# Graph layers on one core: counting row sums with 32-wide weights in four quarters of TensorE, two totals at a time

## What was changed

`DEG` is used as four quarters of 32 partitions. `count_unit` sends each of a unit's four tiles to a quarter of its own, with a window of `picker` 32 wide. `count_total` becomes `count_totals`: every second row it counts two rows' totals, four matmuls in four quarters, and it comes after the second unit of the row (for rows 14 and 15 after the first one and the eleventh). `chosen`, which GpSimd fills at the start, takes the place of `below` in `turn_degrees`, so that the four quarters are added up.

```diff
--- before.py
+++ after.py
@@ -16,6 +16,8 @@
 RING = 12
 QUARTERS = 4
 HEAD = 4
+
+QUARTER = 32
 
 LAYERS = 4
 P_DROP = 0.1
@@ -171,6 +173,7 @@
         scaled = [sbuf(f"scaled{i}", [P, FEATS]) for i in range(2)]
         ident = sbuf("ident", [P, P])
         picker = sbuf("picker", [P, 2 * F - 1])
+        chosen = sbuf("chosen", [P, ROWS])
         degree_rows = sbuf("degree_rows", [P, COLS])
         below = sbuf("below", [P, LAYERS, F])
         bias = sbuf("bias", [P, F])
@@ -213,7 +216,7 @@
         z_done = sem("z_done")
         z_taken = sem("z_taken")
         total_ready = sem("total_ready")
-        total_counted = sem("total_counted")
+        totals_counted = sem("totals_counted")
         deg_copied = sem("deg_copied")
         deg_turned = sem("deg_turned")
         deg_taken = sem("deg_taken")
@@ -327,6 +330,7 @@
             gp.wait_ge(gp_step, 1)
             nc.gpsimd.memset(ident[:, :], 0.0)
             nc.gpsimd.memset(picker[:, :], 0.0)
+            nc.gpsimd.memset(chosen[:, :], 0.0)
             nc.gpsimd.memset(below[:, 0, :], 0.0).then_inc(gp_step, 1)
             gp.wait_ge(gp_step, 2)
             nc.gpsimd.memset(picker[:, F - 1:F], 1.0)
@@ -336,6 +340,12 @@
                                     fill=1.0, base=0, pattern=[[-1, F]],
                                     channel_multiplier=1).then_inc(gp_step, 1)
             gp.wait_ge(gp_step, 3)
+
+            for quarter in range(4):
+                nc.gpsimd.affine_select(out=chosen[:, :], in_=chosen[:, :], compare_op=ALU.not_equal, fill=1.0,
+                                        base=-QUARTER * quarter, pattern=[[-1, ROWS]],
+                                        channel_multiplier=1).then_inc(gp_step, 1)
+                gp.wait_ge(gp_step, 4 + quarter)
             nc.gpsimd.affine_select(out=below[:, 0, :], in_=below[:, 0, :], compare_op=ALU.not_equal,
                                     fill=1.0, base=-F, pattern=[[-1, F]],
                                     channel_multiplier=1).then_inc(consts_ready, 1)
@@ -415,7 +425,7 @@
                 if b > 0:
                     norm_root()
                 if b == LAST:
-                    act.wait_ge(total_counted, ROWS)
+                    act.wait_ge(totals_counted, ROWS // 2)
                     nc.scalar.copy(degree_rows[:, :], DEG[:, :]).then_inc(deg_copied, 1)
                     degree_root()
                     copy_hT(1, 14)
@@ -575,31 +585,33 @@
                                             start=True, stop=True)
                 mm_z.then_inc(z_done, 1)
 
+            def pick(b):
+
+                return picker[:, F - 1 - b:F - 1 - b + QUARTER]
+
             def count_unit(key):
 
-                b = key[1]
-                pick = picker[:, F - 1 - b:2 * F - 1 - b]
-                for k in (0, 2):
-                    for half in range(2):
-                        nc.tensor.matmul(DEG[half * F:(half + 1) * F, :], pick, source_tile(slot(key), k + half),
-                                         start=key == (1, 0, PE_SUMS[0][0]) and k == 0, stop=False)
-
-            def count_total(b):
-
-                pick = picker[:, F - 1 - b:2 * F - 1 - b]
+                for k in range(TPR):
+                    nc.tensor.matmul(DEG[k * QUARTER:(k + 1) * QUARTER, :], pick(key[1]), source_tile(slot(key), k),
+                                     start=key == (1, 0, PE_SUMS[0][0]), stop=False)
+
+            def count_totals(b):
+
                 pe.wait_ge(total_ready, b + 1)
                 for half in range(2):
-                    mm_d = nc.tensor.matmul(DEG[half * F:(half + 1) * F, :], pick,
-                                            row_total[b % 2][:, half * COLS:(half + 1) * COLS],
-                                            start=False, stop=b == LAST)
-                mm_d.then_inc(total_counted, 1)
+                    for r in (b - 1, b):
+                        quarter = r % 2 * 2 + half
+                        mm_d = nc.tensor.matmul(DEG[quarter * QUARTER:(quarter + 1) * QUARTER, :], pick(r),
+                                                row_total[r % 2][:, half * COLS:(half + 1) * COLS],
+                                                start=False, stop=b == LAST)
+                mm_d.then_inc(totals_counted, 1)
 
             def turn_degrees():
 
                 pe.wait_ge(deg_copied, 1)
                 for t in range(TPR):
                     mm_d = nc.tensor.matmul(HT[:, t * ROWS:(t + 1) * ROWS], degree_rows[:, t * P:(t + 1) * P],
-                                            below[:, 0, 0:ROWS], start=True, stop=True)
+                                            chosen[:, :], start=True, stop=True)
                 mm_d.then_inc(deg_turned, 1)
 
             def turn_own(layer, b):
@@ -676,9 +688,10 @@
                     if g in PE_SUMS[b]:
                         count_unit((1, b, g))
                     alone((1, b, g), 0, low, high, i == 0, False, b > 0 and g == b + 1)
+                    if i == min(1, LAST - 1 - b) and b > 0 and b % 2 == 0:
+                        count_totals(b - 1)
                     if i == 0 and b > 0:
                         finish(0, b - 1)
-                        count_total(b - 1)
                 if b >= 2:
                     pe.wait_ge(part_copied, PARTS.index((1, b - 2)) + 1)
                 for g in range(b - 1):
@@ -686,9 +699,8 @@
                     both((1, b, g), 0, low, b == LAST and g == 0, g == 0, False, False)
                     if b == LAST and g == 0:
                         finish(0, b - 1)
-                        count_total(b - 1)
                     if b == LAST and g == 10:
-                        count_total(LAST)
+                        count_totals(LAST)
                     if b == LAST and g == 11:
                         turn_degrees()
                     if b == LAST and g in (12, 13):
@@ -974,7 +986,7 @@
 
             def fold(b):
                 if b >= 2:
-                    dve.wait_ge(total_counted, b - 1)
+                    dve.wait_ge(totals_counted, b // 2)
                 nc.vector.tensor_tensor(row_total[b % 2][:, :], row_sum[:, 0:2 * COLS], row_sum[:, 2 * COLS:4 * COLS],
                                         ALU.add).then_inc(total_ready, 1)
                 dve.wait_ge(total_ready, b + 1)
```

## The computation

```python
h = relu(layernorm(x));  x = x + adj @ dropout(h)
h = relu(layernorm(x))
deg = clip(sum(adj, axis=1) + 1, 1)                 # 8192 row sums
z = concat([h, (adj @ h + h) / deg]) @ W1 + b
x = x + relu(z) / max(norm(relu(z)), 1e-12)
h = relu(layernorm(x));  a = adj + I;  d = sum(a, axis=1) ** -0.5
x = x + (d[:, None] * a * d[None, :]) @ h @ W2
h = relu(layernorm(x))
x = x + concat([h, adj @ h / (sum(adj, axis=1) + 1)]) @ W3.T
```

## Baseline

| | |
|---|---|
| time, median of 3 runs | 1940.22 us (1939.66 to 1942.05) |
| the profiled execution, its own time | 1941.59 us |
| its span | 1939.8 us |
| PE busy | 1906.1 us, 98% |
| VectorE (DVE) busy | 854.9 us, 44% |
| read from HBM | 667.03 MB, in 636 loads of 1.049 MB and smaller ones |

### Profiler output for the unedited kernel

One profiled execution on the slowest core, in us unless ns is written; L12 is line 12 of the kernel. 1 busy time (PEld: TensorE's weight loads), 2 busy tenths in 40 slices (PEclk: granted clock), 3 DMA queues, 4 the chain that ended last, 5 costly groups with the idle time before them and its releaser, 6 DMA issues.

```text
span 1939.8 us, 17861 instructions
## 1 busy us (share of the span) xinstructions
PE 1906.1 (98%) x7216; PEld 750.6 (39%) x7216; DVE 854.9 (44%) x1023; ACT 115.3 (6%) x293; POOL 2.5 (0%) x13
## 2 busy tenths in 40 slices
PE   5999999999999999999999999999999999999998
PEld 2333333333333333344444444344444444344333
DVE  8677999988877763622112111321211110110332
ACT  0000000000000001100000000111000000000000
POOL 0000000000000000000000000000000000000000
PEclk9999999999999999999999999999999999999999
DMA  9999999999888876498888888397999889999998
GB/s 381 421 420 421 421 421 421 421 416 354 339 324 313 306 287 228 173 371 293 291 301 286 300 297 287 149 401 288 398 378 376 339 308 421 375 357 417 360 423 337
DMA packets 95168, 670.30 MB, mean 346 GB/s; under 512 B 11120, under 2 KB 13168, under 8 KB 14192
## 3 DMA queue, kind: packets, MB, share of 16 engines
q1 hardware_dynamic: 92160, 666.94, 87.5%
q10 hardware_dynamic: 2928, 2.23, 0.3%
HBM read 667.03 MB, written 2.10 MB: 345 GB/s over the span
## 4 chain that ended last, share of the span: by engine, by line
PE 91%; DVE 5%; DMA 3%; issue 0%; ACT 0%; SPq 0%; DVEq 0%
PE acc L524 49%; PE acc L553 36%; PE Z L574 3%; DMA ring<-stream_in 2%; PE DEG L584 2%; DMA diag<-stream_in 1%; PE DEG L592 1%; PE HT L615 1%; DVE states L909 0%; DVE z_sb L901 0%; DVE squares L868 0%; DVE z_sb L948 0%; DVE x L950 0%; DVE centred L866 0%; DVE mean L865 0%
## 5 line engine op out<-in xcount | busy, mean ns | idle before, releaser
L524 PE MATMUL acc<-ring,states 128*64 128x512 f32 x4160 | 919.5, 594 | 26.6 <-DMA ring<-stream_in 22.1
L553 PE MATMUL acc<-ring,states 128*128 128x512 f32 x1792 | 778.8, 593 | 0.0
L524 PEld LDWEIGHTS acc<-ring,states 128*64 128x64 f32 x4160 | 297.0, 137 | 603.1 <-issue 594.1
L553 PEld LDWEIGHTS acc<-ring,states 128*128 128x128 f32 x1792 | 336.7, 190 | 414.5 <-issue 414.5
L967 DVE TENSOR_TENSOR row_sum<-row_sum,ring 128x2048 f32<-128x2048 f32 x187 | 428.5, 2292 | 9.1 <-DMA ring<-stream_in 3.8
L901 DVE TENSOR_TENSOR z_sb<-Z,deg_rsqrt 128x256 f32<-128x256 f32 x16 | 6.8, 424 | 336.9 <-PE Z L574 336.8
L934 DVE TENSOR_TENSOR y<-acc,y 64x512 f32<-64x512 f32 x16 | 11.1, 691 | 282.3 <-PE acc L553 274.9
L524 PE MATMUL acc<-diag,states 128*64 128x512 f32 x448 | 103.7, 595 | 0.3 <-DMA diag<-stream_in 0.3
L381 ACT COPY y<-acc 64x512 f32<-64x512 f32 x45 | 26.1, 581 | 1019.8 <-PE acc L524 746.3
L574 PEld LDWEIGHTS Z<-below,y 128*128 128x128 f32 x512 | 62.9, 191 | 50.6 <-issue 14.2
L1028 DVE TENSOR_TENSOR y<-acc,y 64x512 f32<-64x512 f32 x36 | 24.6, 683 | 111.6 <-PE acc L524 111.3
(11 more groups left out here) (76 smaller groups left out, 365.7 us busy)
## 6 DMA issues: line engine op xcount, KB each, us to landing
ring<-stream_in SPq DMA_DIRECT2D x604, 1024.0 KB, 8.9
diag<-stream_in SPq DMA_DIRECT2D x28, 1024.0 KB, 11.2
x<-x_in SPq DMA_DIRECT2D x4, 512.0 KB, 7.3
y<-u_in SPq DMA_DIRECT2D x4, 512.0 KB, 9.0
x_out<-x ACTq DMA_DIRECT2D x16, 128.0 KB, 7.1
below<-w_in ACTq DMA_DIRECT2D x6, 16.0 KB, 6.0
bias<-b_in ACTq DMA_DIRECT2D x1, 32.0 KB, 10.3
```

The costliest lines, as they stand in the source:

```text
L524: return nc.tensor.matmul(half_of(bank, half), h[layer % 2][:, J], moving, start=start, stop=stop)
L553: done = nc.tensor.matmul(acc[bank][:, :], states[:, J * 2 * F:(J + 1) * 2 * F], source_tile(slot(key), k), start=first and k == 0, stop=l ...
```

## Timing with the edit

About level: a run takes 0.27% less time than it did.

The changed kernel takes 1935.56 us (median of 10 runs, 1934.67 to 1936.83) against 1940.3 us before: ratio 0.9973, 95% interval 0.9966 to 0.9981. It is faster, by 4.7 us where 9.6 us was forecast.

A forecast was written before the change was run, and what follows sets the result against it. The stream was to bound rows 2 to 5, TensorE later passes. From 1940.3 us, 7.6 us by row 7 and some 3 us from totals, less 1.5 us for width changes, gave about 9.5 us: 1930.7 us, range 1926.5 to 1942.

The forecast's parts named there:

- Four quarters of the array work side by side.: First pass, TensorE: with four quarters at once, a counted unit falls from 1.72 to about 0.87 us.
- four streams of fp32 no faster than two: Rival, SBUF reads: counting stays at 1.72 us a unit, width changes come on top, about 1944 us; no separate chance given.
- The change frees 18 us over 21 units, less 1.5 us for 50 changes of width.: First pass, TensorE: counting costs 18 us over 21 units at about 0.87 us each; 1.5 us deducted for 50 width changes.
- Rows 2 to 5 go at the stream's pace of 39.9 us from 95.3 us on, so row 7's second unit starts 7.6 us earlier.: First pass: stream paces rows 2 to 5, row 5's diagonal lands near 254.7 us, row 7's second unit starts near 306 us.
- From row 7 the totals give some 3 us more.: First pass from row 7: cheaper counting of totals gains some 3 us; all 32 count matmuls fall from about 14 to 7 us.
- VectorE does not hold this up.: First pass: VectorE's totals come early enough; row 6's was ready at 304.2 us and counted only at 312.70 us.

## Review

### Why the prediction was right in direction and twice too large in size

The change made the kernel 4.7 us faster (1940.3 to 1935.56 us); the forecast was 9.6 us (1930.7 us), with the measured time inside its range of 1926.5 to 1942 us.

**Main cause of the outcome.** The change takes 13.3 us of work from TensorE, but most of it from rows where TensorE has to wait for the stream from HBM. Z, which ends a row, marks the rows here. 3.0 us of the gain come from rows 7 to 15 of the first pass (Z of row 6 to Z of row 15), where TensorE is the limit: totals counted in pairs cost 1.15 us where two single ones cost 1.72. In rows 0 to 6, where all 21 counted units lie, the stream from HBM at 421 GB/s stands just behind TensorE, and only 2.4 us were to be had from Z of row 1 to Z of row 6 (207.6 to 205.2 us). The rest became waiting: TensorE's idle time in the first 104 us grew from 20.1 to 25.0 us, and it waits another 3.5 us between 104 and 310 us, where it never waited before. With the loads of rows 2 to 6 cut to three quarters, and all else as in the changed kernel, that section fell to 199.9 us and the time to 1929.1 us. With 20 of the 21 counted units left out entirely, it stayed at 205.0 us. From Z of row 1 to Z of row 15 the change gained 5.5 us; with the totals alone paired and the units counted as before it was 3.9 us (1936.37 us in all), with the unit counts alone changed 1.6 us (1937.88 us in all).

**"Four quarters of the array work side by side."** Right. A counted unit takes 1.00 us instead of 1.72. The forecast took this from the rows: records of 64-wide weights cost half of those of 128-wide ones (221 against 435 ns). The other side that it named, four streams of fp32 no faster than two (about 1944 us), did not come true.

**"The change frees 18 us over 21 units, less 1.5 us for 50 changes of width."** Mis-sized. A change of width costs about 0.15 us: the unit ahead of a counted one takes 1.87 us instead of 1.72. With two changes a unit, 0.57 us are freed each, 12 us in all. The forecast set 0.03 us a change with no row behind it. The trace has 54 changes to and from 32-wide weights; at 0.15 us they take about 8 us of TensorE's work by this estimate. In rows 2 to 5 this cost little, as the stream was the limit there; it counts in the pairs of totals, of which each costs 1.15 us and not 0.87.

**"Rows 2 to 5 go at the stream's pace of 39.9 us from 95.3 us on, so row 7's second unit starts 7.6 us earlier."** This step failed, and made most of the error. That the stream would be the limit was right, and so was its pace: the diagonal unit of row 5 landed at 254.4 us, forecast near 254.7. But the forecast went on from that landing as if TensorE took the unit up then, as it does in row 1; TensorE came to it only at 258.36 us (261.45 us before). In a row, units that serve layer 0 alone take TensorE 1.72 us, less than the 2.49 us in which they land; those that serve two layers take 3.44 us, more than they take to land, and they stand at the row's end. TensorE catches the stream among the first and cannot use the time ahead; it then falls behind by 0.95 us for each of the others, and each row has one more. So a row took 40.7 us, against 41.5 before: 0.8 us to gain, not 1.7. When 20 of the counts were left out, units of layer 0 alone started every 2.49 us, and from the last wait to Z TensorE took the same 15.6 us in row 3 as with the counts. Row 6 lost 0.7 us, where the forecast had it as before: a pair of totals in place of one total (0.3 us) and a last wait for the stream, behind a unit that landed 1.5 us late. Row 7's second unit started 3.3 us earlier (313.77 to 310.44 us), not 7.6, and 1.0 of the 3.3 us is the single total that row 7 no longer counts.

**"From row 7 the totals give some 3 us more."** From the second unit of row 7 on, where the forecast counts from, it was 2.0 us. From Z of row 6, with row 7's own total left out, it was 3.0 us (455.1 to 452.1 us), and the same with the paired totals alone.

**"VectorE does not hold this up."** Right. With VectorE's sums halved the kernel took 1935.0 us beside 1935.3 us on the same chip.

**The sum.** 3.2 us in rows 2 to 5, less 0.7 in row 6, plus 3.0 in rows 7 to 15, is 5.5 us at Z of row 15; 0.1 us was lost ahead of row 2 and 0.5 us behind, for 4.8 us between the two profiles. The stretch behind Z of row 15 took 1172.1 to 1173.8 us in the eight profiles of all these kernels, so the 0.5 us is within its scatter.

### What to carry to other kernels

Where an engine and the stream that feeds it run within a few per cent of each other, comparing sums of a stage isn't enough: go through the units in order, and let the engine start each one at the later of its landing and the end of the one before. Cheap units followed by dear ones cost more than the mean, and work taken from the cheap part turns into waiting. Single groups of narrow weights between others of another width pay for two changes each, here 0.29 us on a group of 0.86 us. That long runs of them would pay in full is a guess that no run here shows.

### What the runs showed of the hardware that was not expected

Alternating between 64-wide and 32-wide weights added 0.15 us a change, 0.29 us around one group of 8 records that itself would take about 0.86 us (half of 1.72, an estimate). A pair of totals in its place among 64-wide ones costs 1.15 us in all.

At an even 420 to 422 GB/s, the landing of single units still moved by up to 1.5 us between runs of nearly the same program: one unit lands 3.9 to 4.0 us behind the one before it, where 2.49 us is the rule. That is as much as half of the 3.2 us that this change gained in the rows that wait for the stream.
